# Layer 0's second factor made in PSUM by shift matmuls, with later weight loads and low passes one unit behind

### What is the reference?

```python
e = stack([tbl_f[ids[:, f]] for f in range(39)], axis=1)   # (512, 39, 16)
x0 = xk = e
for idx, (W, b) in enumerate([(w0, b0), (w1, b1), (w2, b2)]):   # (39, 39 or 64, 128)
    z = relu(einsum('bhd,bkd,hks->bsd', x0, xk, W) + b[None, :, None])
    if idx != 2:
        xk = z[:, :64, :]
        direct.append(z[:, 64:, :])
    else:
        direct.append(z)
z = sum(concatenate(direct, axis=1), axis=-1)              # (512, 256)
h = concatenate([z, dense_ctx], axis=1)                    # (512, 272)
h = maximum(h @ W_top1 + b_top1, 0)                        # (512, 512)
h = maximum(h @ W_top2 + b_top2, 0)                        # (512, 256)
y = h @ W_top3                                             # (512, 1)
```

### What was edited?

The second factor of layer 0 is no longer loaded. x is loaded twice into the rows of one tile (`x_twice`, rows 0 to 38 and 64 to 102), ScalarE rounds all of it to f32r, and VectorE replaces the second copy by what the rounding left. A matmul with a 0/1 matrix (`circle_r`) adds the two parts and shifts the fields into one of two banks of PSUM, from where VectorE reads them. The matrix and the small vectors come in one tile `consts`. The layout of the rows of layer 0 and its number of rows (117 for 126) change with it. x is stored to DRAM once, without the repeated slots. The split tiles of `w1` are loaded after the first gathers, `w2` after the first x loads, and the first two units of chunk 0 fill `x_spread` straight from DRAM. The low pass of a split unit is issued after the first pass of the next unit. The sequence, the marks, the lags and the banks are changed; xk and z have three banks each.

```diff
-LOWS = {(0, 0): "PVPW", (0, 1): "WWVP", (0, 2): "WPWV", (0, 3): "PWWW", (1, 0): "WPPPP", (1, 1): "WPPVP",
-        (1, 2): "WPVPP", (1, 3): "WPVPP", (2, 0): "WPPPP", (2, 1): "WPPPP", (2, 2): "WPVPP", (2, 3): "WVPPV"}
+LOWS = {(0, 0): "WWWW", (0, 1): "WWWW", (0, 2): "WPWW", (0, 3): "PWWV", (1, 0): "WPVVP", (1, 1): "WPPPP",
+        (1, 2): "WVPPP", (1, 3): "WPVPP", (2, 0): "WVVPP", (2, 1): "WPPPP", (2, 2): "WVPPP", (2, 3): "WPVVV"}
...
-SEQUENCE = ("00:0 00:1 00:2 00:3 10:0 10:1 10:2 10:3 01:0 01:1 10:4 01:2 01:3 20:0 20:1 20:2 "
-            "11:0 11:1 11:2 02:0 02:1 02:2 02:3 11:3 11:4 20:3 20:4 12:0 12:1 21:0 21:1 03:0 "
-            "03:1 21:2 03:2 03:3 21:3 21:4 12:2 12:3 12:4 13:0 13:1 13:2 13:3 13:4 22:0 22:1 "
-            "22:2 22:3 22:4 23:0 23:1 23:2 23:3 23:4")
+SEQUENCE = ("00:0 00:1 00:2 00:3 10:0 10:1 01:0 10:2 10:3 01:1 01:2 01:3 10:4 02:0 02:1 11:0 "
+            "11:1 11:2 20:0 02:2 02:3 20:1 11:3 11:4 20:2 20:3 20:4 03:0 21:0 21:1 03:1 21:2 "
+            "12:0 12:1 12:2 03:2 03:3 12:3 12:4 21:3 13:0 13:1 22:0 13:2 13:3 13:4 22:1 22:2 "
+            "21:4 22:3 22:4 23:0 23:1 23:2 23:3 23:4")
...
+SECOND_AFTER, USED = [], {}
+for i, u in enumerate(ORDER):
+    late = list(waiting)
+    waiting = [i] if u.low != "W" else []
+    if waiting and STAGE_END[u.layer, u.chunk] == i:
+        late, waiting = late + waiting, []
+    SECOND_AFTER.append(late)
+    for j in ([i] if u.low == "W" else []) + late:
+        USED[j] = len(USED) + 1
+assert not waiting
...
+STORE_BEFORE = {1: PLACE[0, 0, 0], 2: PLACE[1, 0, 0], 3: PLACE[0, 1, 2]}
+COPY_BEFORE = {1: PLACE[1, 0, 0], 2: PLACE[0, 1, 2], 3: PLACE[0, 2, 3]}
+SHIFT_BEFORE = {(1, 0): PLACE[1, 0, 0], (1, 1): PLACE[1, 0, 1], (1, 2): PLACE[1, 0, 3], (1, 3): PLACE[0, 1, 3], (2, 0): PLACE[1, 0, 4], (2, 1): PLACE[1, 0, 4], (2, 2): PLACE[1, 1, 0], (2, 3): PLACE[1, 1, 1], (3, 0): PLACE[2, 0, 2], (3, 1): PLACE[2, 1, 0], (3, 2): PLACE[2, 1, 1], (3, 3): PLACE[1, 2, 0]}
...
-Z_BANK = {(0, 0): 0, (1, 0): 1, (0, 1): 2, (2, 0): 3, (1, 1): 0, (0, 2): 1, (1, 2): 2, (2, 1): 1, (0, 3): 0,
-          (1, 3): 3, (2, 2): 0, (2, 3): 1}
-Z_BANKS = 4
+Z_BANK = {(0, 0): 0, (1, 0): 1, (0, 1): 2, (0, 2): 0, (1, 1): 2, (2, 0): 1, (0, 3): 0, (2, 1): 2, (1, 2): 1,
+          (1, 3): 0, (2, 2): 1, (2, 3): 0}
+Z_BANKS = 3
...
+        x_twice = sb("x_twice", [HL, CHUNKS, COLS])
+        x_hl = sb("x_hl", [HL, CHUNKS, COLS], F32R)
...
         @block.sync
         def _(sp):
             sp.dma_start(ids_sb[:, :, :], ids_bases).then_inc(ids_in, 16)
+            sp.dma_start(consts_sb[:, :], consts).then_inc(consts_in, 16)
             sp.dma_start(w0_raw, w0_parts).then_inc(w0_in, 16)
-            sp.dma_start(small_sb[:, :], small).then_inc(small_in, 16)
             n = len(SPLIT_TILES)
             sp.dma_start(w_whole[1][:, :, :], w1[:, n:, :]).then_inc(w_whole_in[1], 16)
-            sp.dma_start(w_raw[1], w1[:, 0:n, :]).then_inc(w_split_in[1], 16)
-
-            sp.dma_start(w_whole[2][:, :, :], w2[:, n:, :]).then_inc(w_whole_in[2], 16)
-            sp.dma_start(w_raw[2], w2[:, 0:n, :]).then_inc(w_split_in[2], 16)
-
-            def load_rep(c):
-                rows = bass.AP(x_dram.tensor, c * CIRCLE * COLS, [[COLS, STEP], [0, REP], [1, COLS]])
+
+            def load_x(c):
+                for row in (0, LOW_ROW):
+                    sp.dma_start(x_twice[row:row + FIELDS, c, :], x_rows[c, :, :]).then_inc(x_twice_in[c], 16)
+                rows = bass.AP(x_dram.tensor, c * FIELDS * COLS, [[COLS, FIELDS], [0, REP], [1, COLS]])
                 sp.dma_start(x_rep[0:R0, c, :], rows).then_inc(x_rep_in[c], 16)
 
-            def load_shifted(c, g0, g1):
-                t0, t1 = g0 * L0_UNIT, min(g1 * L0_UNIT, L0_TILES)
-
-                rows = bass.AP(x_dram.tensor, (c * CIRCLE + t0) * COLS,
-                               [[COLS, STEP], [L0_TILES * COLS, REP], [1, (t1 - t0) * COLS]])
-                sp.dma_start(shifted[c][0:R0, t0:t1, :].rearrange("p t n -> p (t n)"), rows
-                             ).then_inc(shifted_in[c][g0], 16)
-
-            def seed(c):
+            def seed(c, t0):
 
                 for i in range(2):
-                    rows = bass.AP(x_dram.tensor, (c * CIRCLE + i * PAIRED_TILE) * COLS,
-                                   [[0, HALF // SEED], [1, PAIRED_TILE * COLS]])
-                    sp.dma_start(x_spread[i * HALF:(i + 1) * HALF:SEED, c, 0:PAIRED_TILE, :].rearrange(
+                    rows = bass.AP(x_dram.tensor, (c * FIELDS + i * PAIRED_TILE + t0) * COLS,
+                                   [[0, HALF // SEED], [1, (PAIRED_TILE - t0) * COLS]])
+                    sp.dma_start(x_spread[i * HALF:(i + 1) * HALF:SEED, c, t0:PAIRED_TILE, :].rearrange(
                         "p t n -> p (t n)"), rows).then_inc(x_seeded[c], 16)
                 sp.dma_start(x_spread[:, c, PAIRED_TILE, :],
                              x_rows[c, FIELDS - 1, :].partition_broadcast(P)).then_inc(x_last_in[c], 16)
 
-            def load(c, q0, q1):
-
-                t0, t1 = q0 * UNIT, min(q1 * UNIT, PAIRED_TILE)
+            def fill(c):
+
                 sp.wait_ge(x_seeded[c], 2 * 16)
-                for a in range(1, SEED):
-                    sp.dma_start(x_spread[a:P:SEED, c, t0:t1, :], x_spread[0:P:SEED, c, t0:t1, :]
-                                 ).then_inc(x_spread_in[c][q0], 16)
-
-            for c in range(CHUNKS):
-                if c == 1:
-
-                    sp.wait_ge(w0_added, 1)
-                if c == 2:
-
-                    sp.wait_ge(products_made, STAGE_END[0, 0] + 1)
-                sp.wait_ge(x_stored[c], 3 * 16)
-                load_rep(c)
-                for g0, g1 in L0_LOADS[c]:
-                    load_shifted(c, g0, g1)
-                if c == 2:
-
-                    sp.wait_ge(w_lo_ready[1], 1)
-                    sp.wait_ge(w_lo_ready[2], 1)
-                if c == 3:
-
-                    sp.wait_ge(products_made, max(STAGE_END[0, 1], STAGE_END[0, 2]) + 1)
-                seed(c)
-                for q0, q1 in LOADS[c]:
-                    load(c, q0, q1)
+                for q0, q1 in FILLS[c]:
+                    t0, t1 = q0 * UNIT, min(q1 * UNIT, PAIRED_TILE)
+                    for a in range(1, SEED):
+                        sp.dma_start(x_spread[a:P:SEED, c, t0:t1, :], x_spread[0:P:SEED, c, t0:t1, :]
+                                     ).then_inc(x_spread_in[c][q0], 16)
+
+
+            sp.wait_ge(gathers_done[0], 16 * (SLOTS - 1))
+            sp.dma_start(w_raw[1], w1[:, 0:n, :]).then_inc(w_split_in[1], 16)
+
+            sp.wait_ge(x_cleared, 1)
+            sp.wait_ge(x_stored[0], 2 * 16)
+            load_x(0)
+            for g in range(DIRECT):
+                t0 = g * UNIT
+                for i in range(2):
+                    rows = bass.AP(x_dram.tensor, (i * PAIRED_TILE + t0) * COLS, [[0, HALF], [1, UNIT * COLS]])
+                    sp.dma_start(x_spread[i * HALF:(i + 1) * HALF, 0, t0:t0 + UNIT, :].rearrange("p t n -> p (t n)"),
+                                 rows).then_inc(x_spread_in[0][g], 16)
+                if g == 0:
+                    seed(0, DIRECT * UNIT)
+            sp.dma_start(w_whole[2][:, :, :], w2[:, n:, :]).then_inc(w_whole_in[2], 16)
+            fill(0)
+            sp.wait_ge(x_stored[1], 2 * 16)
+            load_x(1)
+            sp.dma_start(w_raw[2], w2[:, 0:n, :]).then_inc(w_split_in[2], 16)
+            seed(1, 0)
+
+            sp.wait_ge(x_stored[2], 2 * 16)
+            load_x(2)
+            fill(1)
+
+            sp.wait_ge(w_lo_ready[1], 1)
+            sp.wait_ge(w_lo_ready[2], 1)
+            seed(2, 0)
+
+            sp.wait_ge(x_stored[3], 2 * 16)
+            load_x(3)
+            fill(2)
+
+            sp.wait_ge(w0_added, 1)
+            seed(3, 0)
+            fill(3)
 
...
-                store(FIELDS, 0, AGAIN_SLOTS, P)
...
+            def split_x_high(c):
+
+                act.wait_ge(x_twice_in[c], 2 * 16)
+                nc.scalar.activation(x_hl[:, c, :], x_twice[:, c, :], ACT.Copy).then_inc(x_hi_made, 1)
...
+                if layer == 0 and c >= XK_BANKS:
+
+                    act.wait_ge(products_made, STAGE_END[2, c - XK_BANKS] + 1)
...
+            def split_x_low(c):
+                dve.wait_ge(x_hi_made, c + 1)
+                hi = x_hl[LOW_ROW:HL, c, :]
+                nc.vector.tensor_tensor(hi, x_twice[LOW_ROW:HL, c, :], hi.bitcast(F32),
+                                        ALU.subtract).then_inc(x_lo_made, 1)
+
...
-                    dve.wait_ge(shifted_in[c][first_of(L0_LOADS[c], g)], 16)
-                    spread, x = shifted[c][0:n, tiles[0]:tiles[0] + len(tiles), :], x_rep[0:n, c, :]
+                    dve.wait_ge(shift_made, L0_UNITS * c + g + 1)
+                    spread, x = shift_bank(c, g)[0:n, 0:len(tiles), :], x_rep[0:n, c, :]
                 else:
...
+            def shift_x(c, g):
+                pe.wait_ge(x_lo_made, c + 1)
+                use = L0_UNITS * c + g
+                if use >= 2:
+
```

(135 more changed lines are left out.)

42 lines of the change are left out of this document (24 added, 18 removed).

### What did one profiled run look like?

How to read it: one execution, slowest core, us unless ns; L and a number is a source line. 1 busy time by engine, 2 the same in 40 slices (tenths; PEclk the granted TensorE clock), 3 DMA queues, 4 the chain that set the end, 5 groups by cost and what they waited for, 6 DMA issues and landing times.

```text
span 138.1 us, 1559 instructions; the slowest of 8 cores (134.6 to 138.1 us)
## 1 busy us (share of the span) xinstructions
PE 92.2 (67%) x530; PEld 78.7 (57%) x530; DVE 88.3 (64%) x81; ACT 52.2 (38%) x76; POOL 80.0 (58%) x55
## 2 busy tenths in 40 slices
PE   0000000234849878737978969979999999999974
PEld 0000000213538765536975849969889889789862
DVE  0020003289084195999999799999999999990020
ACT  0000090413147006583114686067485572720031
POOL 1788777830308932269972559879989496580000
PEclk9999999999999999999999999999999999977999
DMA  5699816972777939895979397500000000000000
GB/s 39 175 309 287 256 13 125 259 142 93 237 256 198 288 108 413 271 255 86 415 258 332 81 438 204 181 0 0 0 5 0 0 0 0 0 5 0 0 0 0
DMA packets 10273, 19.76 MB, mean 143 GB/s; under 512 B 5854, under 2 KB 7638, under 8 KB 9562
## 3 DMA queue, kind: packets, MB, share of 16 engines
q1 hardware_dynamic: 5402, 19.25, 45.1%
q10 hardware_dynamic: 4224, 0.26, 1.9%
q0 software_dynamic: 640, 0.16, 1.5%
HBM read 11.94 MB, written 0.26 MB: 88 GB/s over the span
## 4 chain that ended last, share of the span: by engine, by line
PE 30%; DMA 18%; issue 16%; SPq 15%; DVE 13%; ACT 3%; POOL 2%; DVEq 0%
DMA x_spread<-x_dram 18%; DVE products L468 11%; PE z L536 10%; SPq L309 7%; PE z L549 5%; PE z L543 4%; PE z L544 4%; SPq L284 2%; SPq L291 2%; POOL lows L268 2%; PE xk L559 1%; ACT xk L406 1%; DVE lows L268 1%; PE z L555 1%; PE z L588 1%
## 5 line engine op out<-in xcount | busy, mean ns | idle before, releaser
L268 POOL TENSOR_TENSOR lows<-products,highs 128x1024 fp32r<-128x1024 f32 (+2 forms) x24 | 53.9, 2246 | 28.8 <-ACT highs L393 27.1
L543 PE MATMUL z<-highs,w_hi 128*128 128x256 f32 (+1 forms) x110 | 32.5, 323 | 31.8 <-issue 26.9
L468 DVE TENSOR_TENSOR products<-x_spread,xk 128x1024 f32<-128x1024 f32 x40 | 46.7, 1210 | 6.2 <-ACT xk L406 6.2
L393 ACT ACTIVATE highs<-products 128x1024 fp32r<-128x1024 f32 (+2 forms) x32 | 29.9, 938 | 36.7 <-DVE products L468 32.4
L543 PEld LDWEIGHTS z<-highs,w_hi 128*128 128x128 f32 (+1 forms) x110 | 22.6, 206 | 33.2 <-issue 32.2
L536 PE MATMUL z<-products,w_whole 128*128 128x256 f32 x112 | 29.7, 409 | 2.4 <-DVE products L468 2.4
L544 PE MATMUL z<-highs,w_lo 128*128 128x256 f32 (+1 forms) x110 | 29.3, 295 | 0.0
L549 PE MATMUL z<-lows,w_hi 128*128 128x256 f32 (+1 forms) x110 | 20.6, 304 | 8.7 <-POOL lows L268 6.5
L536 PEld LDWEIGHTS z<-products,w_whole 128*128 128x128 f32 x112 | 21.7, 204 | 5.9 <-issue 3.1
L350 POOL DMA_INDIRECT gathered<-in_tables,rows_sb x20 | 19.3, 965 | 7.7 <-issue 5.1
L544 PEld LDWEIGHTS z<-highs,w_lo 128*128 128x128 f32 (+1 forms) x110 | 22.6, 206 | 0.4
(11 more groups left out here) (35 smaller groups left out, 51.6 us busy)
## 6 DMA issues: line engine op xcount, KB each, us to landing
x_spread<-x_spread SPq DMA_DIRECT2D x9, 352.0 KB, 2.9
x_spread<-x_dram SPq DMA_DIRECT2D x8, 304.0 KB, 7.1
x_spread<-x_spread SPq DMA_DIRECT2D x9, 256.0 KB, 2.4
x_spread<-x_dram SPq DMA_DIRECT2D x2, 882.0 KB
x_spread<-in_w SPq DMA_DIRECT2D x2, 832.0 KB
x_spread<-x_spread SPq DMA_DIRECT2D x9, 128.0 KB, 2.1
x_spread<-in_w_top SPq DMA_DIRECT2D x2, 512.0 KB, 5.3
w_whole<-in_w SPq DMA_DIRECT2D x2, 448.0 KB
```

The lines of the kernel that those rows point to most:

```text
L268: return engine.tensor_tensor(lo, u, hi.bitcast(F32), ALU.subtract)
L393: nc.scalar.activation(dst, src, ACT.Copy).then_inc(his_made, 1)
L468: nc.vector.tensor_tensor(product_of(i), spread, x.unsqueeze(1).to_broadcast([n, len(tiles), COLS]), ALU.mult).then_inc(products_made, 1)
L543: nc.tensor.matmul(zc, hi[0:n, s, :], high, start=(t == 0), stop=False)
```

### How fast was the old version?

| | before |
|---|---|
| time, median of 3 | 140.95 us (140.51 to 141.36) |
| profiled execution: time, span of its slowest core | 139.85 us, 138.1 us |
| TensorE matmul busy | 92.2 us (67%), 530 |
| VectorE busy | 88.3 us (64%) |
| GpSimd busy | 80.0 us (58%) |
| ScalarE busy | 52.2 us (38%) |
| moved by DMA | 19.76 MB, mean 143 GB/s |
| gathers of chunk 0 (5): first issued, last issued until | 3.04 us, 8.99 us |
| first store of chunk 0 to DRAM | 14.89 us |
| idle of VectorE ahead of layer 0 products, for transfers | 8.8 us |
| chain that ended last, largest | PE 30%, DMA 18%, issue 16%, SyncE's queue 15%, DVE 13% |

### Faster or slower?

Change in run time: -7.3%.

The changed kernel took 130.81 us (130.21 to 132.15), the kernel before beside it on the same chip 141.16 us (140.51 to 141.53): a ratio of 0.9267, with a 95% interval of 0.9204 to 0.9329. That is 10.35 us less.

A forecast was written before the change was run, and what follows sets the result against it. The prediction took TensorE to set the end, its queue filling sooner if early stages finish sooner. From 141 us it took 7 (layer 1's start), 5 (VectorE net) and 3 (transfers), added 2 lost at the end: 128 us, range 121 to 136.

The forecast's parts named there:

- the stretched products: VectorE's layer 0 products: with the factor in PSUM no stretching, 12 times some 0.85 us, 10 us less.
- The start of layer 1: After layer 0 of chunk 0: no splits or later transfer waits there, so layer 1 was counted 7 us earlier.
- The net of VectorE: VectorE's work: 10 us less from products, about 5 taken back by low parts and four x subtractions; net 5 us.
- the copy of the next chunk's x: The chunk 1 copy, ahead of the first layer 1 product on ScalarE, VectorE and TensorE; named in counting 7 us.
- The prediction's danger: Later chunks' in-order copies and shifts stop VectorE and TensorE four times for 4 us, giving 145 us; slower had 0.09.
- The first product: Layer 0 of chunk 0, at 25.36 us before: estimated 4 to 5 us earlier.
- TensorE's work as unchanged: TensorE over the kernel: added shift matmuls against fewer splits in layer 0, about nothing net.
- the 28 shift matmuls: Short matmuls added on TensorE to shift x, about 3.5 us.
- 2 us of the gains lost: At the end of the kernel, some 2 us of the gains lost because TensorE sets it.
- the transfers: Fewer transfers take away 3 us of VectorE's 8.8 us of idle time before the layer 0 products.

### Why was the prediction right, and what was wrong in it?

The prediction was 128 us, 121 to 136, with 0.88 for faster; the change brought 141.16 to 130.81 us. The direction and the range held, and so did one mechanism, the stretched products. The start of layer 1 did not come as forecast, and the delay of the low passes was missing from the sum, so the near hit of the total is in part luck.

**The main cause.** TensorE, which sets the end, stands idle less between 38 and 95 us (busy 55.82 of 57 us against 45.83), because VectorE feeds it faster and low passes no longer stop it. In the kernel before it waited 6.5 us for GpSimd's low parts there, 2.6 for ScalarE's high parts and 2.4 for products; in the changed one 1.2 for products and, of those, nothing else. VectorE's layer 0 products fell from 20.7 to 9.7 us of busy time once their second operand came from PSUM. Reading that operand from SBUF again in the changed kernel, with all else kept, cost 3.9 us (134.67 us, ratio 0.9573 against 0.9267, intervals apart). Reading a PSUM operand (ones) in its place in the kernel before gave a ratio of 0.9759 (0.9609 to 0.9909). The low pass one unit behind is the second part: without it the changed kernel took 134.45 us, 3.6 us more (ratio 0.957). Put alone into the kernel before it gave nothing (ratio 1.0018, 0.9948 to 1.0088); there TensorE's waits for products grew from 2.4 to 5.0 us. With the PSUM operand in, and the loads of the shifted x out, the same delay gave 2.5 us by the ratios, inside the noise. So it seems to pay only where VectorE is quick enough to fill the time; that the new sequence is what makes it pay is not excluded.

**Right: the stretched products.** The prediction expected the layer 0 products to lose their stretching in PSUM, 10 us of VectorE's time. They lost 11.0 us: the mean of the twelve large ones went from 1519 and 1595 to 686 ns, and a run that changed only the place of the operand brought back a product of 2891 ns. GpSimd's low parts, which also read SBUF, take 2.4 us in the median, and 0.69 + 2.2 gives the 2.9 us, as if the product waited for most of one; in the kernel before, the four products of one chunk lasted 9.57 us beside five such low parts in a row. The Trainium skill, in "SBUF — State Buffer", section "SBUF: two separate sides", says that a VectorE instruction with two SBUF inputs and a GpSimd instruction that reads SBUF contend for a shared pair of ports, exclusively and for the whole instruction. The traces agree: 691 and 693 ns at most with one operand in PSUM, up to 2891 with both in SBUF. The net of VectorE was forecast as 5 us less and was 7.7 (88.3 to 80.6): the subtractions on x and the changed number of low parts took back less than forecast.

**Wrong: layer 1 was to start 7 us earlier.** It started 0.65 us earlier on the slowest core (37.79 against 38.44) and 1.6 us in the median of the cores, though layer 0 had given its xk 7.9 us earlier (29.55 against 37.44). The prediction had named the copy of the next chunk's x that stands ahead of layer 1 on three engines, and still counted 7 us. The load of that x was issued at 31.42 us, behind fills that waited for transfers until 27.68, and it landed at 36.89. When that load alone was moved ahead of the fills, layer 1 started 3.5 us earlier in the median of the cores (33.4 against 36.9), so its place in the queue held the start for that long. Yet the time was 129.27 us, with a ratio (0.9224) inside the error of the changed kernel's, while the mean span of a core fell from 126.7 to 124.5 us: here an earlier start is not worth its whole length at the end of the slowest core. The prediction's danger, four stops of 4 us for the copies of later chunks, came as one stop of 8.3 us, and it did not cancel the gains. The first product was also 2.6 us earlier, and not 4 to 5: the first store came 4.3 us earlier, but the first load of x then followed 6.2 us behind it, against 4.1.

**Wrong: no term for TensorE's idle time and for the delay of the low passes.** The prediction took TensorE's work as unchanged, which held in its total (94.0 against 92.2 us busy), though the 28 shift matmuls took 8.1 us and not 3.5. It had 2 us of the gains lost because TensorE sets the end. But TensorE's idle time ahead of the end is where the gain lies, and the delay that was left out of the sum is worth 3.6 us in the changed kernel. The missed term and the overrated start partly cancelled. That the total was off by 3 us only is luck to that extent.

**Mis-sized: the transfers.** 3.34 MB less are moved, and VectorE's waits for transfers ahead of layer 0 products fell from 8.8 to 1.6 us; with 3.0 us of new waits for the shift matmuls, 4.2 us less are left, where 3 were forecast. But leaving the 882 KB loads out of the kernel with the factor in PSUM moved the ratio from 0.9759 to 0.9687 only, inside the error, since VectorE waited for xk in their place (7.4 to 13.1 us).

**Not foreseen: the clock.** TensorE did 0.18 us of work between 30 and 38 us, and the granted clock was 0.57 between 30 and 40 and 0.74 between 40 and 50 us; the rows of the kernel before have 1.00 there. The difference in speed is smaller than these rows say: the first eight layer 1 matmuls took 3.75 us in both kernels, and a matmul fell from 0.41 to 0.28 us at about 44 us before and 46 us after. The clock also fell to 0.55 from 123 us on, in the tower, where before it was 1.00 from 131 us to the end. The sixteen matmuls of the tower's second layer took 3.2 us from the first to the last, against 1.95.

**Left open.** The kernel before with the PSUM factor, without the loads and with the delay has a ratio of 0.9509, and the changed kernel has 0.9267. The difference, some 3.4 us, lies in the new sequence and marks (GpSimd's full low parts went from 24 to 17), the later weights and the real shifts, and was not taken apart. Nor was the later loading of the weights tried alone.

### What carries over to other kernels?

A VectorE instruction with both operands in SBUF that runs beside GpSimd can take four times as long; look at the spread of the durations of one shape (minimum, median, maximum), not at its mean, and see whether one operand can be in PSUM. Before a pass is delayed to hide a wait, see whether the engine that makes the next input is quick enough to fill the gap: the same edit gave nothing in one kernel, where TensorE then waited longer for products, and 3.6 us in the other. And a step that stands ahead of others on several in-order engines is as late as its transfer, so look at where its load stands in the queue before an earlier start is counted as a gain.

### What did the runs show of the hardware?

In the changed kernel TensorE idled from 29.5 to 37.8 us, and its granted clock was at the lower of its two levels (1.2 GHz, 0.50) from 32 to 44 us, although TensorE was busy for 5.43 of the last 6 us. The stretches show it:

```profile
30.00:38.00 8.00, 0.18 (x1) 0.18 (x2) 0.63 (x2) 1.32 (x3) 0.00 (x0) 0.59 1.05 307
38.00:44.00 6.00, 5.43 (x17) 4.42 (x18) 6.00 (x6) 3.07 (x3) 2.37 (x1) 0.50 0.70 189
...
123.00:128.80 5.80, 3.98 (x23) 3.25 (x22) 0.72 (x3) 0.84 (x3) 0.00 (x0) 0.55 0.00 0
```

Idle time alone doesn't give the clock: the kernel before was at 1.00 from 131 us to the end with TensorE busy for 4.05 of 7 us, and at 0.83 between 120 and 130 us with TensorE busy all the time:

```profile
38.00:44.00 6.00, 4.19 (x12) 3.48 (x13) 4.62 (x4) 3.83 (x5) 2.04 (x1) 1.00 0.74 215
...
120.00:130.00 10.00, 10.00 (x58) 9.11 (x58) 3.99 (x4) 1.47 (x2) 3.72 (x2) 0.83 0.01 2
131.00:138.00 7.00, 4.05 (x31) 3.29 (x30) 1.27 (x4) 1.62 (x5) 0.00 (x0) 1.00 0.00 0
```

Nor does a row of 1.00 say that matmuls run at their full pace. The first eight matmuls of layer 1, first in the kernel before (clock 1.00 between 38 and 44 us), then in the changed one (0.50):

```profile
39.81 3.75 PE L536 MATMUL z<-products,w_whole 128*128 128x256 f32 x8 [2.40 <-DVE products L468]
```

```profile
39.16 3.75 PE L612 MATMUL z<-products,w_whole 128*128 128x256 f32 x8 [0.57 <-DVE products L525]
```

A layer 1 matmul on a high part took 0.41 us at 43.8 us in both kernels, and 0.28 us from 44.2 us on before and from 46.3 us on after. Look at the duration of one shape beside the clock. In the tower the matmuls of the second layer took 421 ns in the median, where the kernel before had 275.

The stores of x to DRAM took longer from issue to landing in the changed kernel: the medians of the eight cores are 2.9 to 5.7 us, against 2.3 to 3.1 in the kernel before, whose stores are of other sizes. The first held the chain for 5.6 us. What slows them was not tested.
